# The odd cores' program placed behind the comparison, with another order and pace of loads in the tiles run for the state alone

### What is the reference?

```python
h = layernorm(x)
mixed = silu(causal_conv4(h @ W_qkv.T))          # depthwise, 4 taps, 3072 channels
q, k, v = split(mixed); z = h @ W_z.T            # 16 heads of 64
beta = sigmoid(h @ W_b.T)
g = -exp(A_log) * softplus(h @ W_a.T + dt_bias)
q, k = l2norm(q) * HD ** -0.5, l2norm(k)
S = S * exp(g_t) + outer(k_t, v_t * beta_t)      # a scan over time, one state a head
o_t = q_t @ S
x = x + (o * rsqrt(mean(o * o) + 1e-6) * silu(z)) @ W_out.T
x = x + ffn(layernorm(x))                        # weights unfolded from two small factors
```

### What was edited?

- The comparison is turned round: the odd cores' program follows it directly, and the even cores' stands behind it and is jumped to.
- In a state tile SyncE issues the first two transposes of the next tile's input ahead of the first transpose of v, which moves from the second to the third step of its loop, where the second transpose of v follows it.
- In a state tile GpSimd's load of x waits for the projection of the same step as well.
- The eight loads of output weights go into the last four state tiles, two in each, instead of all into the last. Each keeps its wait for a projection.
- At the start, the first weight slot is loaded with the five others, behind the wait for the third block of x, instead of ahead of it.

```diff
-        def x_load(m):
+        def x_load(m, u, cc):
             if m >= 4 * NT:
                 return
+            pool.wait_ge(sem("pe_proj"), p.wpos[(u, cc)] + 1)
             pool.wait_ge(sem("v_norm"), p.xprev(m)[-1] + 1)
             pool.dma_start(out=xhomes[p.xhome(m)], in_=xrow(m)).then_inc(sem(p.xsem(m)[0]), 16)
...
             if not p.own(u):
                 for i in range(8):
                     w_load(u, V_ + i)
-                    if u == NPRE - 1:
-                        wout_load(u, V_ + i, i)
+                    if u >= NPRE - 4 and i in (2, 6):
+                        wout_load(u, V_ + i, 2 * (u - NPRE + 4) + i // 4)
                     if i % 2 == 1:
-                        x_load(p.xnext(4 * u + 4 + i // 2))
+                        x_load(p.xnext(4 * u + 4 + i // 2), u, V_ + i)
                 continue
...
             if not p.own(u):
                 for i in range(8):
                     weights(u, V_ + i)
-                    if i >= 1:
+                    if i == 1:
+                        x_turn(m, False)
+                        x_turn(m + 1, False)
+                    if i == 2:
+                        v_turn(u, 0)
+                    if i >= 2:
                         v_turn(u, i - 1)
                     if i >= 4:
                         k_turn(u, i)
-                    if 1 <= i < 5:
+                    if i in (3, 4):
                         x_turn(m + i - 1, False)
                 continue
...
-    nc.gpsimd.dma_start(out=wr[0], in_=d_w[K_]).then_inc(sem("wload32_0"), 16)
...
     nc.gpsimd.wait_ge(sem("x2"), 16)
-    for i in range(1, NW):
+    for i in range(NW):
         nc.gpsimd.dma_start(out=wr[i], in_=d_w[K_ + i]).then_inc(sem(f"wload32_{i}"), 16)
 
-    with nc.If(half < 1):
+    with nc.If(half > 0):
+        programs(Plan(SPLIT, 8 - SPLIT))
+    with nc.Else():
         programs(Plan(0, SPLIT))
-    with nc.Else():
-        programs(Plan(SPLIT, 8 - SPLIT))
```

### What does the profiler show before the change?

The page is one execution under the profiler, slowest core; times in us unless marked ns, Lnnn a source line. Parts: engine busy times, 40 slices in busy tenths (PEclk is TensorE's granted clock), DMA queues, the critical chain, the costliest instruction groups (busy, mean ns, idle before and its releaser), DMA issues.

```text
span 741.4 us, 16726 instructions; the slowest of 8 cores (720.9 to 741.4 us)
## 1 busy us (share of the span) xinstructions
PE 660.6 (89%) x4586; PEld 299.4 (40%) x4586; DVE 410.5 (55%) x877; ACT 363.6 (49%) x571; POOL 127.4 (17%) x216
## 2 busy tenths in 40 slices
PE   1799799899799897689988999999999999998987
PEld 1344334344344343244434444444444444443432
DVE  5277247156146255035557664666876457576774
ACT  2456166355255255156554776246356634636420
POOL 2211001001001002012533330232132121122100
PEclk9999999999899899889999999999999999999999
DMA  8999976966966959989999759247574842534404
GB/s 189 250 148 198 269 161 167 211 157 165 194 152 176 196 147 177 171 172 168 186 215 194 193 119 249 64 109 165 120 185 132 239 88 68 130 88 128 159 1 143
DMA packets 155891, 119.37 MB, mean 161 GB/s; under 512 B 118028, under 2 KB 119326, under 8 KB 155792
## 3 DMA queue, kind: packets, MB, share of 16 engines
q1 hardware_dynamic: 142256, 93.23, 54.2%
q0 software_dynamic: 13536, 24.97, 18.5%
HBM read 87.51 MB, written 15.32 MB: 139 GB/s over the span
## 4 chain that ended last, share of the span: by engine, by line
PE 58%; issue 10%; ACT 9%; SPq 8%; DMA 8%; DVE 6%; DVEq 1%; ACTq 0%
PE pRG L415 26%; PE pRG L429 12%; PE pRG L615 6%; PE pRG L567 5%; DMA s_vt<-s_v 3%; SPq L1953 3%; SPq L1932 3%; DMA s_kt<-s_k 3%; ACT L902 2%; PE pO L515 2%; DMA s_lnxT<-s_ln 1%; ACT L1001 1%; PE pG L441 1%; PE pA L478 1%; ACT s_v L902 1%
## 5 line engine op out<-in xcount | busy, mean ns | idle before, releaser
L415 PE MATMUL pRG<-s_lnxT,s_w 128*128 128x512 bf16 x1408 | 342.4, 388 | 2.3 <-ACT s_v L902 1.8
L415 PEld LDWEIGHTS pRG<-s_lnxT,s_w 128*128 128x128 bf16 x1408 | 130.6, 99 | 154.5 <-issue 15.2
L429 PE MATMUL pRG<-s_pre,s_diag 128*128 128x512 bf16 x608 | 159.4, 384 | 10.0 <-DVE s_pre L1253 5.8
L1253 DVE CAST s_pre<-pRG 128x512 bf16<-128x512 f32 x76 | 52.7, 693 | 134.8 <-PE pRG L415 134.0
L880 ACT CAST s_pre<-pRG 128x512 bf16<-128x512 f32 x76 | 44.5, 585 | 91.0 <-PE pRG L415 91.0
L429 PEld LDWEIGHTS pRG<-s_pre,s_diag 128*128 128x128 bf16 x608 | 56.6, 99 | 77.4 <-issue 19.9
L902 ACT ACTIVATE s_v<-pRG 128x512 bf16<-128x512 f32 x64 | 37.8, 597 | 73.4 <-DMA s_vt<-s_v 38.9
L1361 DVE TENSOR_TENSOR s_kt<-s_kt,s_ekT 128x512 bf16<-128x512 bf16 x64 | 42.1, 687 | 52.0 <-DMA s_kt<-s_k 51.4
L1771 POOL TENSOR_SCALAR_AFFINE_SELECT s_dsb<-s_dsb 128x1024 bf16<-128x1024 bf16 x24 | 29.2, 1215 | 154.1 <-ACT s_dsb L975 154.1
L890 ACT ACTIVATE s_k<-pRG 128x512 bf16<-128x512 f32 x64 | 38.2, 597 | 33.5 <-PE pRG L429 31.9
L615 PE MATMUL pRG<-s_wbig,s_ln2T 128*128 128x512 bf16 x192 | 45.9, 390 | 0.0
(11 more groups left out here) (172 smaller groups left out, 754.6 us busy)
## 6 DMA issues: line engine op xcount, KB each, us to landing
s_w<-wscr SPq DMA_DIRECT2D x144, 256.0 KB, 3.3
s_x<-x SPq DMA_DIRECT2D x16, 512.0 KB, 5.2
s_w<-wcat POOLq DMA_DIRECT2D x32, 256.0 KB, 7.2
wscr<-s_w SPq DMA_DIRECT2D x32, 256.0 KB, 6.3
s_xa<-x SPq DMA_DIRECT2D x10, 512.0 KB, 5.7
s_xa<-x POOLq DMA_DIRECT2D x10, 512.0 KB, 5.7
s_x<-x POOLq DMA_DIRECT2D x8, 512.0 KB, 6.7
y<-s_x SPq DMA_DIRECT2D x8, 512.0 KB, 3.0
```

What stands on the lines that cost most here:

```text
L415: ins = pe.matmul(ps, wr[i % NW][:, chunk(dc)], lnxT[u % 2][:, dc, :], start=(dc == 0), stop=(dc == 7))
L429: ins = pe.matmul(ps, dg[:, cc, chunk(tap)], pre[:, i % NB, tap:tap + 512], start=(tap == 0), stop=(tap == 3))
L1253: dve.tensor_copy(out=pre[:, i % NB, 3:515], in_=pR[p.bank[(u, cc)]]).then_inc(sem("v_pre"), 1)
```

### What were the times without the change?

| what | us |
|---|---|
| time, median of 3 runs | 746.43 (745.57 to 751.14) |
| the profiled execution | 743.0 |
| its span, slowest core (core 5) | 741.4 |
| spans of the even cores 0, 2, 4, 6 | 722.0, 726.1, 724.6, 720.9 |
| spans of the odd cores 1, 3, 5, 7 | 740.6, 739.1, 741.4, 737.7 |
| PE busy on core 5 | 660.6 (89%) |
| DVE, ACT, POOL busy on core 5 | 410.5, 363.6, 127.4 |

### Did it help?

Run time went up by 0.97%.

The change made the kernel slower by about 1%: 758.39 us (median of 4 runs, 752.0 to 766.97) against 746.47 before, a ratio of 1.0097 with a 95% interval of 1.0055 to 1.0139. A second series gave 755.16 us against 746.80, a ratio of 1.0115 (1.0056 to 1.0173).

What follows compares the result with a forecast made beforehand. TensorE was taken to bound both kinds of core, the slowest core setting the time. With odd cores at 720 to 724 us, even ones would end last at 731 (726.1 + 4.9) in span; some 3 more gave 734, range 727 to 742.

Steps and rivals of the forecast that it cites:

- half of 26.4 us gained in the state tiles: Odd core's state tiles: of TensorE's waits for transposed v (20.7 us) and transposed input (5.7 us), half gained, 13 us.
- relief for v's transposes: State tiles: output weights spread over four tiles and x loads held back should let the transposes land sooner.
- a small charge against it: State tiles: v's first transpose stands behind two of the input, which brings it closer to its use; no separate size.
- The odd cores, forecast at 720 to 724 us: From 741.4 us, less 4.9 at the start, 13 in the state tiles and a few more from the clock.
- The granted clock: On the odd cores: a few us more gained where the clock no longer falls after a wait.
- The start's 4.9 us: Start-up: first convolution at 31.54 us (odd) against 26.69 (core 4); the difference, read as the jump's price, passes to even cores.
- The even cores: End of the kernel: they would take on the jump's price, 726.1 + 4.9 = 731.0 us, and end last.
- The sum: Whole kernel: the even cores' span of about 731 us, brought to a time of 734 us.
- The way to slower that I named: Five state tiles each wait some 3 us longer for v's first transpose, nothing gained elsewhere: 736.5 + 15, about 756 us; slower 0.08.

### Why was the prediction wrong?

The forecast was 734 us (727 to 742), faster; the kernel became 1% slower, 758 and 755 us in two series. In what follows the odd cores are the four that first run five tiles for the state alone (the state tiles), and v is what TensorE needs transposed for these tiles' state matmuls; waits and tile times are means of these four unless a core is named.

**The main cause is SyncE's new order.** The two transposes of the next tile's input, which nothing needs until that tile begins (37 us later on core 5), go ahead of v's first transpose, which TensorE wants some 6 us after v is ready. Put alone into the kernel before, this order cost 4.1% (1.0410, interval 1.0324 to 1.0497), and the wait for v rose from 20.4 to 59.7 us an odd core; added to the new start alone it took the time from 1.0041 to 1.0270. In the whole change, at 1.0115, the wait was 37.2 us; with the old order put back into it the kernel took 1.0039 of the time before, with a wait of 27.9 us. That order's cost is partly hidden in the whole change, since the held-back loads of x, a part of the same change, give back over 1% of it: without them the changed kernel took 1.0236. What is left is small, and the order needs company to cost it: with the order kept and the output weights all back in the last state tile the kernel took 1.0052. The intervals of 1.0115, 1.0052 and 1.0039 overlap, so in the whole change the order's share is not told apart from that of the spread weights; that the order by itself is harmful is shown.

**The step that failed first: the term "half of 26.4 us gained in the state tiles" had the wrong sign.** The 26.4 us were core 5's waits for transposed v and transposed input; I had counted the spread output weights and the paced x as relief for v's transposes, and the order as a small charge against it. What the runs showed: on core 5 of the changed kernel v's first two tiles were ready at 60.2 us, SyncE was still issuing the input's transposes until 63.4, issued v's from 66.4 to 76.5, and TensorE waited 14.8 us. The transposed input did come earlier (its wait fell from 4.9 to 1.6 us an odd core, the mean of four), but v lost 16.8 us. Of the relief, the spread weights, beside the new order, only moved a cost: with all of them back in the last state tile the second to fourth tiles took 52.7 us each instead of 56.7, the fifth 67.1 instead of 58.2. The odd cores, forecast at 720 to 724 us, spanned 737.2 to 748.9. The granted clock, which I had hoped would no longer fall, was 0.964 instead of 0.975 on core 5: in the slice of 75 to 94 us, in which that wait of 14.8 us ends, it is 0.7.

**The start's 4.9 us were gained and then lost.** I had read a price of 4.9 us for the jump and handed it from the odd cores to the even ones. The start did move that way: the odd cores' first convolution from 32.9 to 25.5 us, the even cores' (mean of four) from 26.2 to 30.0, a gain of 7.4 and a loss of 3.8; as the first weight slot moved too, the price of the jump alone is not shown. The step that failed was to carry this gain to the end. With the start alone changed, the first state tile was over at 91.3 and 92.3 us in two profiles, against 92.3 before, and the kernel took 1.0041 (1.0003 to 1.0078). In that tile the wait for v rose from 4.3 to 8.0 us. The DMA engines were busy throughout from 25 to 95 us in both (shares of 1.06 to 1.13 on core 5) and moved nearly the same bytes a second (190 and 237 GB/s before, 196 and 235 with the new start). I conclude, without a run that takes transfers away, that a TensorE that starts earlier waits longer for what they bring. The Trainium skill, DMA: Bandwidth & Descriptors, section "Issuing engines are not separate DMA queues", says that transfers started by the sync and the GpSimd engine run on the same 16 engines and interleave. The traces agree: with the order alone changed, GpSimd's last two loads of x in a state tile took 10.9 to 13.1 us from issue to landing instead of 6.6 to 6.9, and SyncE's first two transposes of the input 6.4 to 9.0 instead of 4.8 to 5.4 (medians over each odd core's execution); and with those loads held back the wait for transposed v was 37.2 us instead of 52.6.

**The even cores did not end last.** I had them at 731 us, 4.9 above the slowest of before; their spans stayed at 719.7 to 724.0 us, as before (720.9 to 726.1), though their first convolution came 4 us later. The odd cores set the end in every profile. The sum had a slip besides: to the span of 731 I added the 3 us between the time and the profiled execution, not the 5 between the time and its span, which gives 736.

**The way to slower that I named was the one that happened**, at 0.08: three microseconds more of waiting for v in each state tile, with nothing gained elsewhere, 756 us. The place was right; the sizes were 17 us of v in all, 10.5 of them in the first tile (14.8 us instead of 4.3). That its 756 us fell between the two measured times is in part luck: it kept the start's gain, which was lost, and left out the other parts, of which the held-back loads gave back over 1%.

Open: why the start alone is 0.4% slower rather than the same. The second to fourth tiles took 55.7 us instead of 54.5 with no edit in them. That the odd cores now run ahead of the even ones and meet other transfers would be an explanation, but it was not tried; nor were the comparison and the weight slot run apart. Beside the new order the new start may even have paid (1.0410 without it, 1.0270 with it, intervals that just overlap), and beside the old order the spread weights (1.0118 without them, 1.0039 with them, the loads of x held back in both, intervals that overlap); why the parts change one another's worth is open too.

### What carries over to other kernels?

Where the DMA engines are as busy as here, the issue order is the schedule: put what TensorE needs next ahead of what it needs in the next tile, however early that one is ready. A gain at the start is worth only what is left of it at the end of the first stage that is bound by something else; read that stage's DMA share before counting it. Before counting relief from moving a load, look at what the place has that it moves to. Parts of one change are worth running apart and together: here the price of the order went from 4.1% alone to under 1% beside the other three.

### What did the runs show of the hardware?

A DMA transpose that SyncE issues can keep it for as little as 1.17 us, but two in a row took 8.09 and 10.11 us in the first state tile of the changed kernel, where the DMA share was 1.23 (row below: core 5 from 60 to 95 us; busy time of PE, PEld, DVE, ACT and POOL, clock, DMA share, GB/s), and 13.47 us in a fifth tile that loads all output weights. A high share alone does not do it: from 82 to 90 us, at 1.02, the single transposes of the same core took 1.17 to 1.28 us. SyncE issues nothing else meanwhile, so what stands behind in its order is delayed though it is ready.

```profile
60.00:95.00 35.00, 20.09 (x170) 9.03 (x169) 9.83 (x24) 7.65 (x14) 2.64 (x5) 0.80 1.23 208
```

A program that is jumped to reached its first convolution 2 to 4 us later on the even cores (26.2 us before, 28.3 and 30.0 in two profiles of the change) and 7 us later on the odd ones (32.9 us before, 25.9 with the new start alone); the move of the first weight slot is in both numbers. The Trainium skill, Runtime: NRT & Kernel Launch, section "Instruction fetch mechanics", says that a taken branch to a target outside the fetched window waits for a transfer of its instructions. The chains agree in kind, with "issue" gaps of 5.97 and 4.05 us on the odd core before and of 7.79 us on the even core after; the page gives no size.
